# Eight-core decoder layer: order of the score matmuls, waits, head constants and unread matmuls

## The diff under test

- Self E sets: the shift matmul now comes before the fp32 scores, in block order a = 2, 1, 0, 3, and the last fp32 matmul ends the tile. The set therefore waits for `shift` ahead of its fp32 scores.
- `scores` goes through the blocks outside and the tiles inside (`turn_no`), so that successive matmuls belong to different tiles, and waits once for all its banks at its start.
- `newly` knows the order in which each engine raises its semaphores (the list `SIGNALS`): a wait is left out when a later signal of the same engine has been waited for already.
- Head: the constants are made on VectorE, the padding of V on ScalarE (both were on GpSimd), window 0 is one 224-column strip in place of four of 128 columns (512), and only half of `max_parts` is zeroed.
- `keep_warm` issues matmuls of 512 columns whose result nobody reads: 17 of them ahead of and between the first transposes and projections, 6 more up to and among the first M sets. Before, the function is there and nothing calls it.
- The lists of the work on all the engines are in a new order, and so are the banks.

```diff
-def newly():
+def newly(places, name_of):
     waited = {}
     def new(s, value):
-        if waited.get(s, 0) >= value:
+        key, place = places.get((name_of[s], value), (name_of[s], value))
+        if waited.get(key, -1) >= place:
             return False
-        waited[s] = value
+        waited[key] = place
         return True
...
-        window = [sb("window0", [BLOCK, 4, T], BF16), sb("window1", [BLOCK, 3, BAND], BF16)]
+        window = [sb("window0", [BLOCK, BAND + T], BF16), sb("window1", [BLOCK, 3, BAND], BF16)]
...
                 for _ in range(count):
-                    nc.tensor.matmul(banks[n][:, :], ones[:, 0:P], ones[:, :], start=True, stop=True)
+                    nc.tensor.matmul(banks[n][:, :].rearrange("p (i k) -> p i k", i=I), ones[:, :],
+                                     ones[:, :].unsqueeze(1).to_broadcast([P, I, P]), start=True, stop=True)
...
+            def exp_step(s, p, b, r, step, turn_no):
...
+                if s == SELF:
+                    a = (3, 2, 1, 0)[turn_no] if step == 0 else (2, 1, 0, 3)[turn_no]
+                    rows, lo, hi = key_block(a)
+                    heads = dst[rows, :].rearrange("p (i t) -> p i t", i=I)
+                    if step == 0:
...
+                        q = BAND - BLOCK * a
+                        nc.tensor.matmul(heads, ident_rows[g, :],
+                                         window_rows[0][g, q:q + T].unsqueeze(1).to_broadcast([32, I, T]),
+                                         start=True, stop=False, skip_group_check=True,
+                                         tile_position=(32 * r, BLOCK * a))
+                    if step == 1:
+                        if new(shift_ready, u + 1):
+                            pe.wait_ge(shift_ready, u + 1)
...
+                        nc.tensor.matmul(heads[:, :, lo:hi], pair_sel[g, b, 0:BLOCK], shift[g, u, :, lo:hi],
+                                         start=False, stop=False, skip_group_check=True,
+                                         tile_position=(32 * r, BLOCK * a))
+                    if step == 2:
...
+                        last = nc.tensor.matmul(heads[:, :, lo:hi],
+                                                kq[p][g, 0, T * b + BLOCK * a:T * b + BLOCK * a + BLOCK],
+                                                kq_heads[p][g, :, 1, T * b + lo:T * b + hi],
+                                                start=False, stop=True, skip_group_check=True,
+                                                tile_position=(32 * r, BLOCK * a))
...
             def scores(*tiles):
+                latest = {}
+                for _, _, _, _, _, n in tiles:
+                    for s, value in taken[n]:
+                        latest[s] = max(value, latest.get(s, 0))
+                for s, value in latest.items():
+                    if new(s, value):
+                        pe.wait_ge(s, value)
...
                 for step in range(3):
-                    for what, s, p, b, r, n in tiles:
-                        if what == "M":
-                            max_step(s, p, b, r, n, step)
-                        else:
-                            exp_step(s, p, b, r, n, step)
+                    for turn_no in range(4):
+                        for what, s, p, b, r, n in tiles:
+                            if what == "M":
+                                max_step(s, p, b, r, step, turn_no)
+                            else:
+                                exp_step(s, p, b, r, step, turn_no)
...
+            keep_warm(0, 3)
             spread_window(1, 0)
+            keep_warm(1, 1)
             spread_window(0, 1)
+            keep_warm(2, 9)
             turn_x(0, 0, 2)
-            turn_cross_weights(3)
+            keep_warm(3, 4)
+            project_kq(0, 3)
             turn_x(0, 1, 4)
...
+            turn_cross_weights(4)
+            scores(("M", 0, 0, 0, 2, 0), ("M", 0, 0, 1, 0, 7), ("M", 0, 0, 0, 3, 6), ("M", 0, 0, 1, 1, 1))
+            keep_warm(2, 1)
+            project_kq(2, 2)
+            scores(("M", 0, 0, 0, 0, 4), ("M", 0, 0, 0, 1, 5))
+            keep_warm(0, 1)
...
         def _(pool):
...
-                nc.gpsimd.memset(ones[:, :], 1.0).then_inc(ones_made, 1)
-                nc.gpsimd.memset(neg_half[:, :], -0.5).then_inc(neg_half_made, 1)
...
-            zero_max_parts()
             root_of(0, 0)
             root_of(0, 1)
-            pad_v(SELF, 0)
             root_of(0, 2)
...
         def _(act):
...
             load_weights(0)
+            zero_before(0)
+            pad_v(SELF, 0)
+            pad_v(SELF, 1)
             take_window(1)
...
         def _(dve):
...
+            def make_constants(_):
+                nc.vector.memset(neg_half[:, :], -0.5).then_inc(neg_half_made, 1)
+                nc.vector.memset(ones[:, :], 1.0).then_inc(ones_made, 1)
+                nc.vector.memset(window[1][:, :, :], 0.0).then_inc(windows_zero[1], 1)
...
+                nc.vector.memset(window[0][:, :], 0.0).then_inc(windows_zero[0], 1)
+                nc.vector.memset(max_parts[:, :, :, 2:4, :], 0.0).then_inc(max_parts_zero, 1)
```

More of the change, by code:

```diff
@@ L44, in newly, with signal_places @@
+def signal_places():
+    places = {}
+    for engine, names in SIGNALS.items():
+        count = {}
+        for place, name in enumerate(names.split()):
+            count[name] = count.get(name, 0) + 1
+            places[name, count[name]] = engine, place
+    return places
+def newly(places, name_of):
     waited = {}
     def new(s, value):
-        if waited.get(s, 0) >= value:
+        key, place = places.get((name_of[s], value), (name_of[s], value))
+        if waited.get(key, -1) >= place:
@@ L186, in _ @@
         def _(pe):
-            new = newly()
+            new = newly(places, name_of)
             taken = [() for _ in range(8)]
@@ L302, in max_step @@
                             pe.wait_ge(ident_rows_made, 1)
[L303 to L309, removed]
-                    else:
+                        nc.tensor.matmul(heads, ident_rows[g, :],
+                                         window_rows[1][g, min(a, 2), :].unsqueeze(1).to_broadcast([32, I, BAND]),
+                                         start=True, stop=False, skip_group_check=True,
+                                         tile_position=(32 * r, BLOCK * a))
+                    if step == 1:
+                        if new(k_split[p], 1):
+                            pe.wait_ge(k_split[p], 1)
+                        k = T * b + BLOCK * (a - 2)
+                        last = nc.tensor.matmul(heads[:, :, lo:hi],
+                                                kq[p][g, 1, T * b + BLOCK * a:T * b + BLOCK * a + BLOCK],
+                                                kq_heads[p][g, :, 0, k + lo:k + hi],
+                                                start=False, stop=True, skip_group_check=True,
+                                                tile_position=(32 * r, BLOCK * a))
+                elif turn_no == 0:
+                    if step == 0:
                         if new(mask_rows_in, 64):
@@ L315, in max_step @@
                         c = TC * (PAIR * p + b)
-                        nc.tensor.matmul(dst[:, 0:I * TC], ones[32 * r:32 * r + 3, 0:P],
+                        nc.tensor.matmul(dst[:, 0:I * TC], ones[32 * r:32 * r + 3, :],
                                          mask_rows[32 * r:32 * r + 3, c:c + TC].unsqueeze(1).to_broadcast([3, I, TC]),
                                          start=True, stop=False, skip_group_check=True, tile_position=(32 * r, 0))
[L319 to L332, removed]
+                    if step == 1:
                         if new(cq_ready, p + 1):
@@ L354, in exp_step @@
                             pe.wait_ge(ident_rows_made, 1)
[L355 to L360, removed]
@@ L380, in exp_step @@
                                          skip_group_check=True, tile_position=(32 * r, 0))
[L381 to L394, removed]
+                    if step == 2:
+                        if new(shift_ready, u + 1):
+                            pe.wait_ge(shift_ready, u + 1)
+                        if new(pair_sel_made, 1):
+                            pe.wait_ge(pair_sel_made, 1)
                         last = nc.tensor.matmul(dst[0:TC, :], pair_sel[g, b, 0:TC],
@@ L510, in spread_window @@
                     pe.wait_ge(ident_groups_made, 1)
-                cols = (4 * T, 3 * BAND)[which]
+                cols = (BAND + T, 3 * BAND)[which]
                 nc.tensor.matmul(take(("window", which), n)[:, 0:cols], ident_groups[:, :, :].rearrange("p r y -> p (r y)"),
-                                 window[which][:, :, :].rearrange("p a k -> p (a k)"), start=True, stop=True)\
+                                 window[0][:, :] if which == 0 else window[1][:, :, :].rearrange("p a k -> p (a k)"),
+                                 start=True, stop=True)\
                     .then_inc(windows_spread[which], 1)
@@ new lines, in _ @@
```

(177 more changed lines are left out.)

580 lines of the change are left out of this document (258 added, 322 removed).

## The program it belongs to

```python
# x: 64 x 128 x 128, context: 64 x 77 x 128, 16 heads of 8
x = x + self_attn(ln(x), Wq, Wk, Wv, Wo)              # keys: each query's last 64 tokens
x = x + cross_attn(ln(x), ctx, mask, ...)             # 77 keys, softmax(q k / sqrt(8) + mask * -100)
x = x + ffn(ln(x), Wr, Wk, Wv, mu_r, mu_k)
# self_attn
scores = einsum('bhld,bhlwd->bhlw', q, k_win) * scale
scores = where(invalid, -inf, scores)
ctx = einsum('bhlw,bhlwd->bhld', softmax(scores), v_win)
# ffn
xk = mu_k * x + (1 - mu_k) * x_prev                   # x_prev: x one token earlier; xr likewise
out = sigmoid(xr @ W_r.T) * (relu(xk @ W_k.T) ** 2 @ W_v.T)
```

## The kernel as it stood

| what | us |
|---|---|
| median of 3 runs | 121.38 (121.17 to 121.90) |
| profiled execution, its own time | 121.52 |
| span of the 8 cores in it | 118.4 to 119.8 |
| TensorE matmuls busy, slowest core | 103.6 (87%) |
| VectorE busy | 82.3 (69%) |
| ScalarE busy | 61.1 (51%) |
| GpSimd busy | 49.1 (41%) |
| share of TensorE in the chain that ended last | 72% |
| share of VectorE, of GpSimd in that chain | 11%, 5% |
| granted TensorE clock, mean of the cores | 0.993 to 1.000 |

### One profiled run, no edit

How to read it: one execution, slowest core, us unless ns; L and a number is a source line. 1 busy time by engine, 2 the same in 40 slices (tenths; PEclk the granted TensorE clock), 3 DMA queues, 4 the chain that set the end, 5 groups by cost and what they waited for, 6 DMA issues and landing times.

```text
span 119.7 us, 5011 instructions; the slowest of 8 cores (118.4 to 119.8 us)
## 1 busy us (share of the span) xinstructions
PE 103.6 (87%) x1860; PEld 67.5 (56%) x1860; DVE 82.3 (69%) x254; ACT 61.1 (51%) x126; POOL 49.1 (41%) x117
## 2 busy tenths in 40 slices
PE   0119988999999997899999899999999999989970
PEld 0008854366556555566776654554457647878860
DVE  2988899999468727732089898798536742888542
ACT  0354160216704464485943548906779779544230
POOL 5798886889600001940074489290000030331200
PEclk9999999999999999999999999999999999999999
DMA  2553003000000000000000000000000000001021
GB/s 66 156 153 77 12 6 91 3 5 0 8 5 5 0 5 3 5 5 5 0 5 0 0 5 0 3 5 0 3 5 0 5 0 0 5 3 44 0 88 44
DMA packets 5378, 2.48 MB, mean 21 GB/s; under 512 B 1144, under 2 KB 5356, under 8 KB 5356
## 3 DMA queue, kind: packets, MB, share of 16 engines
q1 hardware_dynamic: 5212, 2.11, 6.6%
q10 hardware_dynamic: 144, 0.07, 0.2%
HBM read 1.65 MB, written 0.53 MB: 18 GB/s over the span
## 4 chain that ended last, share of the span: by engine, by line
PE 72%; DVE 11%; issue 8%; POOL 5%; ACT 1%; DVEq 1%; POOLq 0%; ACTq 0%
PE bank L435 13%; PE bank L378 7%; PE bank L327 7%; PE bank L368 5%; PE bank L337 4%; PE bank L211 4%; PE bank L234 4%; PE bank L390 4%; PE bank L357 3%; PE bank L469 3%; PE bank L305 3%; PE bank L449 3%; PE bank L316 2%; PE bank L395 2%; DVE xn L1266 2%
## 5 line engine op out<-in xcount | busy, mean ns | idle before, releaser
L1301 DVE TENSOR_REDUCE neg_max<-bank 128x4 f32<-128x384 f32 (+1 forms) x64 | 28.9, 509 | 8.5 <-PE bank L327 5.2
L965 ACT ACTIVATE probs<-bank,mask_cols 77x512 f32<-77x512 f32 x32 | 19.8, 684 | 5.5 <-PE bank L395 5.5
L960 ACT ACTIVATE probs<-bank 128x512 f32<-128x512 f32 x32 | 16.8, 600 | 9.1 <-PE bank L390 9.1
L435 PE MATMUL bank<-probs,v_heads 128*32 128x128 f32 (+1 forms) x512 | 18.4, 277 | 0.3 <-issue 0.3
L435 PEld LDWEIGHTS bank<-probs,v_heads 128*32 128x32 f32 (+1 forms) x512 | 12.7, 109 | 7.3 <-issue 6.9
L828 POOL TENSOR_SCALAR spreads<-moments 128x2 f32<-128x2 f32 x12 | 3.2, 267 | 26.3 <-DVE moments L1250 25.8
L819 POOL TENSOR_SCALAR kq_heads<-kq,head_mask 128x256 f32<-128x256 f32 x16 | 7.4, 481 | 13.4 <-ACT kq L925 13.4
L811 POOL TENSOR_SCALAR ck_heads<-ck,head_mask 128x154 f32<-128x154 f32 x16 | 6.2, 404 | 15.5 <-ACT ck L917 15.4
L368 PE MATMUL bank<-kq_heads,kq 32*32 32x384 f32 (+2 forms) x256 | 12.0, 408 | 0.5 <-issue 0.4
L801 POOL TENSOR_SCALAR kq_heads<-kq,head_mask 128x256 f32<-128x256 f32 x24 | 11.4, 495 | 2.4 <-ACT kq L893 2.4
L327 PE MATMUL bank<-kq_heads,kq 32*32 32x384 f32 (+2 forms) x256 | 11.2, 406 | 0.0
(11 more groups left out here) (117 smaller groups left out, 196.3 us busy)
## 6 DMA issues: line engine op xcount, KB each, us to landing
x<-x SPq DMA_DIRECT2D x4, 128.0 KB, 3.7
y<-x SPq DMA_DIRECT2D x4, 128.0 KB, 1.8
ctx<-ctx SPq DMA_DIRECT2D x4, 77.0 KB
w_raw<-L_attn_Wq ACTq DMA_DIRECT2D x1, 64.0 KB, 2.6
wT<-L_attn_Wk SPq DMA_DIRECT2D x1, 64.0 KB, 2.8
wT<-L_attn_Wv SPq DMA_DIRECT2D x1, 64.0 KB, 3.8
w_raw<-L_xattn_Wq SPq DMA_DIRECT2D x1, 64.0 KB, 3.0
w_raw<-L_xattn_Wk SPq DMA_DIRECT2D x1, 64.0 KB, 3.1
```

What stands on the lines that cost most here:

```text
L435: last = nc.tensor.matmul(dst[32 * c:32 * c + 32, T * (2 * b + half):T * (2 * b + half) + T], v_heads[s][p % 2][0:KEYS[s], b, I * r + i, : ...
L960: nc.scalar.activation(dst[:, b, r, :], src[:, :], ACT.Exp).then_inc(exp_done, 1)
L965: nc.scalar.activation(dst[0:TC, b, r, :], src[0:TC, :], ACT.Exp, bias=mask_cols[:, c:c + 1])\
L1301: nc.vector.tensor_reduce(neg_max[:, unit_no[s, p], r, b, :], bank_of["max", s, p, b, r][:, 0:I * keys].rearrange("p (i k) -> p i k", i=I) ...
```

## Forecast, written ahead of the run

It took the head to be bound by GpSimd's constants ahead of the first normalized x, and the rest by TensorE. 121.4 - 2.5 (head) - 0.5 (sets and fewer waits) = 118.4 us, range 115.8 to 120.6 us.

## Measured

New time over old: 1.010, so slower.

| | kernel before | changed kernel |
|---|---|---|
| median | 121.28 us (120.83 to 121.90, 4 runs) | 122.71 us (122.44 to 126.37, 4 runs) |
| ratio to before | 1 | 1.010, 95% interval 1.005 to 1.015 |
| profiled execution: time, spans of the cores | 121.52 us, 118.4 to 119.8 us | 126.37 us, 115.6 to 124.8 us |

The account below looks back on a forecast made before the run.

Parts of the forecast that it names:

- The head: Start of the kernel: constants off GpSimd, narrower window and faster early transposes save 3.4 us at most, 2.5 us counted.
- Early fp32 work: Early transposes in the head: 421 ns drops to 272 ns if unread matmuls mend it, bringing some 0.8 us.
- The inside of the sets and fewer waits: In the sets: alternating between tiles may let matmuls overlap better; with fewer waits, 0.5 us together.
- The new lists: Reordered work on all engines: no gain counted; new order named only as possibly taking TensorE time where none is spare.
- The strongest way to the other side: E sets wait for `shift`, unread matmuls and new order take full TensorE's time; head's gain is lost, about 122.5 us.

## Review

### Why the prediction was wrong

**Main cause.** The change makes the kernel slower because, with its new lists of work, the granted clock of TensorE falls to half on single cores behind the hand-over from the self units to the cross units. The new list puts 16 cross M tiles ahead of the first cross E set (12 before), and near 68 us TensorE stands still for 1.2 us until VectorE has reduced two of them. On at least one of eight cores in each of four runs, seven of 32 core executions in all, the granted clock then falls from 1.00 to 0.50 (2.4 to 1.2 GHz). In the traced run that begins near 71 us and lasts 10 to 17 us; of the other runs only the means are known, 0.958 on one core, which is what 10 us at half clock make of 120 us. Such a core ends at about 121 us or later, the others at 115.3 to 117.3 us (116.3 us in the mean), and the slowest core is the metric. Three kernels show it: with four unread matmuls put into that wait, and nothing else changed, all 32 core executions stayed at 0.995 or more and the kernel took 119.30 us, 0.984 of the time of before; with the lists, banks and waits of before, the rest of the change kept but for six unread matmuls, it took 118.35 us, 0.972; the change as it stands takes 122.71 us, 1.010. The load is not to blame: twelve more unread matmuls at the hand-over also kept the clock up (120.31 us, 0.989), and with none in the whole kernel single cores still fell, in three of four runs. Not shown is whether the clock needs the wait shortened or the work beside it, and what picks the cores, since all eight have the same wait.

**The head, forecast at 2.5 us: about right.** The memsets taken off GpSimd, the narrower window and the unread matmuls bring the first reduction of a maximum 2.6 us forward in the mean of the cores (from 18.66 to 15.43 us on core 0). With the head alone the kernel took 118.97 us, 0.983 of before, which is about 2.1 us; the spans of its cores are 3.4 us shorter in the mean (115.4 against 118.8 us), and why the time follows only in part stays open.

**Early fp32 work, forecast to go from 421 to 272 ns and to bring 0.8 us: right.** The four weight transposes take 272 ns in the changed kernel. That alone says little, as they also stand later in its list, at 13.18 us, and with that list they take 272 ns even without any unread matmul. But with the old lists and the unread matmuls ahead of them, where they begin at 8.95 us, it is 273 ns. With every unread matmul taken out, the cores that kept their clock ended about 1 us later (117.2 against 116.3 us, in different series of runs).

**The inside of the sets and fewer waits, forecast at 0.5 us together: not shown.** The self score matmuls overlap better: 128 of them, of 488 ns each, cover 9.6 in place of 11.7 us. Beside the new head the time was 1.1% lower with the new inside than without, with overlapping intervals, but the cores ended no earlier (115.5 against 115.4 us). On the kernel before alone it cost 1.5%, with a fall of the clock in the head on the slowest core that was profiled. The fewer waits were not measured by themselves. The sets also have a share in the wait at the hand-over: they gather the waits for all their banks at the start, and matmuls that needed only the first bank could begin there after 0.6 in place of 1.2 us.

**The new lists, no term in the sum: this is the step that failed.** The forecast read the rows at granted clock 1.00, took that clock as given, and summed only terms of work and waiting. The new order of the lists had no term and no reason for having none, and whether it opens a hole in TensorE's work was not asked. The wait itself is cheap, 1.2 us on cores that still end about 3 us earlier than before; what it sets off costs 5 us and more on a core. The undisturbed cores, at about 117 us for the slowest of them plus the 1.5 us by which a run's time exceeds that span, would have given about 118.5 us. That the sum of 118.4 us fits them is in part luck: the head shortened the spans by more than its term, and the new lists took some of it back. Even apart from the clock they are no gain: cores that kept it end at 116.3 us with the new lists and at 115.5 us with the old ones (in different series, and with six unread matmuls fewer).

**The strongest way to the other side, named at 122.5 us.** Its time was close and its mechanism was not. It said that sets would stand still for `shift` and that unread matmuls and the new order would take time from a full TensorE. No wait of TensorE for `shift` shows among the waits of the changed kernel. Added unread matmuls do take time, as the undisturbed cores end at 117.1 us with four more and at 117.4 us with twelve more, against 116.3 us, in different series, but the kernel gets faster, because the clock stays up. The longest wait behind the head is the one of 1.2 us for the maxima:

```profile
PE bank L278 <- DVE ones L1253: 1.5, 1, 1.5
PE bank L399 <- DVE neg_max L1415: 1.2, 1, 1.2
```

### What to carry to other kernels

When a schedule is reordered, look for where TensorE gets the least to do, not only for what the critical chain waits for: here the clock fell behind a wait of 1.2 us, and that cost 5 us. Read span and clock of every core and of every run before the median; a kernel whose cores end at 116 us but for one at 121 us has one defect, not a slow schedule. If the hole can't be closed, a few unread matmuls exactly in the wait can be enough, four here; with twelve the slowest cores ended later (118.7 to 118.9 against 117.5 to 118.0 us).

### What the runs showed of the hardware

- The same program falls on some cores and not on others, and on other ones in each run: in the trace of the changed kernel all eight cores wait for 1.19 to 1.23 us. On the four that fell the wait ended at 68.78 to 69.38 us, on the four others at 67.46 to 68.67 us. That is no rule: with all unread matmuls taken out, a core whose wait ended at 70.21 us kept its clock, and one at 69.97 us fell. What chooses the core stays open.
- The clock of core 1 fell near 71 us, some 2 us after the wait was over, when TensorE was busy again. It stayed at 0.50 for 10 us there and for about 17 us on core 2, with TensorE busy in every window of it.
- The granted clock reads 1.00 in the head of the kernel with the new sets alone, while one pair of 128x256 fp32 matmuls takes 1.06 us there and a like pair 2.3 us later 0.60 us. Timeline of its core 0:

```profile
11.78 1.06 PE L246 MATMUL bank<-xT,wT 128*128 128x256 f32 x2
...
14.09 0.60 PE L246 MATMUL bank<-xT,wT 128*128 128x256 f32 x2
```

So early in this span the durations say more than that record does. The Trainium skill, page "TensorE: Matmul & The Clock Gate", section "What's actually happening", calls the lower clock the default and says that activity lifts it; these durations agree.
